# Sixteen chunks of each convolution fetched row by row by SyncE instead of gathered by GpSimd

## The edit

Sixteen chunks of each convolution (numbers 166, 245, 324, 404 and so on, up to 1348, most of them 80 apart, or one in five tiles) are no longer gathered by GpSimd. After its other work of each tile, SyncE issues 26 DMAs of one row each, at an address that it has loaded into a register from a table of source indices in SBUF, into one of two buffers of 128 rows. When 128 rows have landed and the ring slot is free, ScalarE copies the buffer into the slot. TensorE waits for that copy where it waited for the gather. The first attention lookups start four tiles later (`FIRST_LOOK`). The buffers and the indices lie in space that is free at that time.

```diff
-FIRST_LOOK = 12
+FIRST_LOOK = 16
+def released_at(e):
+    return next(j for j in range(NT) if LB[min(j + 1, NT - 1)] > e - RING)
+ROWS_PER_TILE = 26
+FIRST_ROWS, MARGIN = 1, 2
+LAST_AT = 85
+ROW_REGS = 8
+def row_chunks():
+    chunks = []
+    while True:
+        done = FIRST_ROWS + ceil((len(chunks) + 1) * P / ROWS_PER_TILE)
+        e = next((e for e in range(ET) if released_at(e) >= done + MARGIN), ET)
+        if e >= ET - RING or released_at(e) > LAST_AT:
+            return chunks
+        chunks.append(e)
...
+def chunk_wait(eng, s, c, e):
+    if e in BY_ROWS:
+        eng.wait_ge(s.copied, c * NROW + BY_ROWS.index(e) + 1)
+    else:
+        gather_wait(eng, s, pooled(c, e))
 def pool_conv(pool, t, s, a, c):
-    for u in range(c * ET, (c + 1) * ET):
+    for e in POOLED:
+        u = c * ET + e
         need = released(u - RING)
         if need > done:
             pool.wait_ge(s.agg, need)
             done = need
-        gather(pool, s, u, t.ring[:, (u + OFF) % RING, 0:w], table, t.srci[:, e:e + 1])
+        gather(pool, s, pooled(c, e), t.ring[:, (u + OFF) % RING, 0:w], table, t.srci[:, e:e + 1])
+def sp_rows(sp, t, s, c, j, table):
+    w = TW if c == 0 else D
+    first = (j - FIRST_ROWS) * ROWS_PER_TILE
+    for r in range(max(first, 0), min(first + ROWS_PER_TILE, NROW * P)):
+        m, p = divmod(r, P)
+        if p == 0:
+            if (c, m) == (0, 0):
+                sp.wait_ge(s.rowidx, 16)
+            elif (c, m) == (1, 0):
+                sp.wait_ge(s.bpread, 1)
+            elif m >= 2:
+                sp.wait_ge(s.copied, c * NROW + m - 1)
...
+        if p % ROW_REGS == 0:
+            sp.reg_load(t.row_regs, t.rowidx[m:m + 1, p:p + ROW_REGS])
+            t.row_at = [sp.snap(r, min_val=0, max_val=N - 1) for r in t.row_regs]
+        at = t.row_at[p % ROW_REGS]
+        sp.dma_start(row_buffer(t, c, m)[p:p + 1, 0:w], table[bass.ds(at, 1), :]).then_inc(s.rowdone[c][m % 2], 16)
+def act_rows(act, t, s, i, third):
+    c = i // NT
+    w = TW if c == 0 else D
+    for m, e in enumerate(BY_ROWS):
+        need = released(c * ET + e - RING)
+        if divmod(need - 1, NTH) == (i, third):
+            act.wait_ge(s.rowdone[c][m % 2], 16 * P * (m // 2 + 1))
+            act.wait_ge(s.agg, need)
+            act.copy(t.ring[:, (c * ET + e + OFF) % RING, 0:w], row_buffer(t, c, m)[:, 0:w]).then_inc(s.copied, 1)
 def pe_sums(pe, t, s, ps, i, between, tj):
-            gather_wait(pe, s, c * ET + seen)
+            chunk_wait(pe, s, c, seen)
 def act_fast(act, t, s, ps):
     for i in range(NT):
+        for third in range(NTH):
+            act_rows(act, t, s, i, third)
         act_sum(act, t, s, ps, i)
         act_hidden(act, t, s, ps, i)
 def act_fast2(act, t, s, ps):
...
+        act_rows(act, t, s, i + 1, 0)
         act_sum(act, t, s, ps, i)
         act_norm(act, t, s, ps, i - 1)
+        act_rows(act, t, s, i + 1, 1)
...
         act_turned(act, t, s, ps, i - 1, True)
+        act_rows(act, t, s, i + 1, 2)
 def sp_node_tiles(sp, t, s, a, c, table, fast):
     for i in range(c * NT, (c + 1) * NT):
...
+        if fast:
+            sp_rows(sp, t, s, c, j, table)
```

More of the change, by code:

```diff
@@ L123 @@
 SLOTS = lookup_slots()
+def released_at(e):
[12 more added lines that the diff above has]
+        chunks.append(e)
+BY_ROWS = row_chunks()
+NROW = len(BY_ROWS)
+POOLED = [e for e in range(ET) if e not in BY_ROWS]
+OWN_IDX = 64
+assert OWN_IDX + NROW <= P
 ACT_STATS = (0, 1, 2, 6, 7, 8)
@@ L201, in views @@
     t.bp = sb("bp", [P, D])
-    t.onesr = sb("onesr", [1, P])
+    ones = sb("onesr", [P, P])
+    t.onesr = ones[0:1, :]
+    t.rowidx = ones[OWN_IDX:OWN_IDX + NROW, :].bitcast(I32)
     t.onesc = sb("onesc", [P, 1])
@@ L299, in views @@
     assert o <= WORK, o
+    rows1, _ = take(t.G3.rearrange("p a b -> p (a b)"), 0, [2, TW])
+    t.rows = [[rows1[:, b, :] for b in range(2)], [t.bp[:, :], t.srci[:, 0:D].bitcast(F32)]]
+    t.rows_first = t.out[:, 0, :]
     t.attn = work[:, o - 2 * D - 2 * (D + 8):o - 2 * (D + 8)].rearrange("p (a b) -> p a b", b=D)
@@ L453, in semaphores @@
     s.given = sem("given")
+    s.rowidx = sem("rowidx")
+    s.rowdone = [[sem(f"rowdone{c}{b}") for b in range(2)] for c in range(2)]
+    s.copied = sem("copied")
+    s.bpread = sem("bpread")
     s.lo = sem("lo")
@@ L496, in sp_begin @@
     sp.dma_start(t.lbub[0:1], a.lbub).then_inc(s.lbub, 16)
+    sp.dma_start(t.rowidx, a.srcS).then_inc(s.rowidx, 16)
     sp.dma_start(t.iota[:, :], bcast_rows(a.iota, P)).then_inc(s.bias, 16)
@@ L958, in gather, with pooled @@
     pool.indirect_dma_start(out, None, table, bass.IndirectOffsetOnAxis(idx, 0)).then_inc(s.g[u % NSEM], 16)
+def pooled(c, e):
+    return c * len(POOLED) + POOLED.index(e)
+def chunk_wait(eng, s, c, e):
[3 more added lines that the diff above has]
+        gather_wait(eng, s, pooled(c, e))
 def read_upto(c, j, k):
@@ L986, in pool_conv, with row_buffer @@
             done = need
-        e = u - c * ET
-        gather(pool, s, u, t.ring[:, (u + OFF) % RING, 0:w], table, t.srci[:, e:e + 1])
+        gather(pool, s, pooled(c, e), t.ring[:, (u + OFF) % RING, 0:w], table, t.srci[:, e:e + 1])
+def row_buffer(t, c, m):
+    return t.rows_first if (c, m) == (1, 1) else t.rows[c][m % 2]
+def sp_rows(sp, t, s, c, j, table):
[10 more added lines that the diff above has]
+                sp.wait_ge(s.copied, c * NROW + m - 1)
+            if (c, m) == (1, 3):
+                for v in range(NSEM):
+                    gather_wait(sp, s, pooled(1, next(e for e in range(D, ET) if e in POOLED)) + v)
+        if p % ROW_REGS == 0:
[12 more added lines that the diff above has]
+            act.copy(t.ring[:, (c * ET + e + OFF) % RING, 0:w], row_buffer(t, c, m)[:, 0:w]).then_inc(s.copied, 1)
 def psum_iota(ps, b):
@@ L1034, in dve_hidden @@
         v.scalar_tensor_tensor(t.U, t.U, dj, t.b1[:, :], ALU.mult, ALU.add).then_inc(s.U, 1)
-        ch.did(v.tensor_tensor(t.X[:, j, :], t.X[:, j, :], t.bp[:, :], ALU.add))
+        added = v.tensor_tensor(t.X[:, j, :], t.X[:, j, :], t.bp[:, :], ALU.add)
+        if j < NT - 1:
+            ch.did(added)
+        else:
+            added.then_inc(s.bpread, 1)
         return
@@ L1050, in dve_norm @@
     v.wait_ge(s.Z2, n + 1)
+    v.wait_ge(s.bpread, 1)
     ch.sync()
@@ L1453, in sp_looks @@
         sp.wait_ge(s.lo, 16)
+        sp.wait_ge(s.copied, NROW + 2)
     for n, ph, q in SLOTS.get(j, []):
@@ L1594, in sp_node_tiles @@
     load(0)
+    if fast and c == 0:
+        t.row_regs = [sp.alloc_register(f"row{k}") for k in range(ROW_REGS)]
     for i in range(c * NT, (c + 1) * NT):
@@ L2243, in layout @@
         "srcT": tiles(np.concatenate([src, np.zeros_like(pad)])),
+        "srcS": np.ascontiguousarray(src[0:(ET - 1) * P].reshape(ET - 1, P)[BY_ROWS]),
         "dstT": parity(np.concatenate([dst, pad])),
@@ L2284 @@
     a.srcT = given("srcT")
+    a.srcS = given("srcS")
     a.dstT = given("dstT")
```

## The program it belongs to

```python
def _gcn_conv(h, W, b, src, dst, n):          # called twice; src, dst have self loops added
    h = h @ W
    deg = segment_sum(ones, dst); dinv = rsqrt(deg)
    msgs = h[src] * (dinv[src] * dinv[dst])[:, None]
    return segment_sum(msgs, dst) + b

h = relu(layernorm(x)) @ W_pre + b_pre
h = relu(_gcn_conv(h, W1, b1, src, dst, n))
h = relu(_gcn_conv(h, W2, b2, src, dst, n))
x = x + h @ W_post + b_post
h = relu(layernorm(x))
x = x + attention(h)       # per node: softmax over 4 heads, rows looked up by col[:n]
```

## Baseline

| | before |
|---|---|
| time, median of 3 runs | 4163.81 us (4160.72 to 4165.83) |
| the profiled execution's own time | 4162.75 us |
| its span | 4160.9 us |
| busy: TensorE / GpSimd / VectorE / ScalarE | 76% / 73% / 32% / 10% |
| granted TensorE clock, mean | 0.838 |

### One profiled run, no edit

One profiled execution on the slowest core, in us unless ns is written; L12 is line 12 of the kernel. 1 busy time (PEld: TensorE's weight loads), 2 busy tenths in 40 slices (PEclk: granted clock), 3 DMA queues, 4 the chain that ended last, 5 costly groups with the idle time before them and its releaser, 6 DMA issues.

```text
span 4160.9 us, 38773 instructions
## 1 busy us (share of the span) xinstructions
PE 3173.0 (76%) x12039; PEld 1988.5 (48%) x12039; DVE 1328.8 (32%) x2790; ACT 397.6 (10%) x1113; POOL 3028.7 (73%) x3173
## 2 busy tenths in 40 slices
PE   6578877877878777877877777777777777777776
PEld 5344444444444444443444454555445554555566
DVE  7222222222222222222222333332224444434556
ACT  7000000000000000000001101111111011110112
POOL 3677777777777777777767777777777777777773
PEclk9877787787777788788779989888999999999986
DMA  8544444444444444444434444443344444444454
GB/s 242 143 121 115 121 118 118 120 116 120 115 121 121 116 121 116 121 121 116 121 100 119 119 120 118 118 118 111 113 114 118 118 118 121 115 120 126 121 168 143
DMA packets 248751, 514.13 MB, mean 124 GB/s; under 512 B 62491, under 2 KB 141832, under 8 KB 248296
## 3 DMA queue, kind: packets, MB, share of 16 engines
q0 software_dynamic: 150048, 410.73, 35.7%
q1 hardware_dynamic: 98504, 100.82, 8.4%
HBM read 471.70 MB, written 39.64 MB: 123 GB/s over the span
## 4 chain that ended last, share of the span: by engine, by line
POOL 65%; issue 22%; PE 5%; DMA 4%; DVE 2%; ACT 1%; POOLq 0%; SPq 0%; DVEq 0%; ACTq 0%
POOL sb_big L958 65%; DMA sb_big<-T,sb_srci 3%; PE bank L1242 2%; PE bank L569 1%; PE bank L1719 0%; DMA T<-sb_big 0%; ACT sb_big L789 0%; DVE sb_big L1823 0%; DMA sb_work<-LO 0%; PE bank L1704 0%; POOLq L952 0%; PE bank L1168 0%; PE bank L1169 0%; DVE sb_looks L665 0%; DVE sb_big L855 0%
## 5 line engine op out<-in xcount | busy, mean ns | idle before, releaser
L958 POOL DMA_INDIRECT sb_big<-T,sb_srci x3126 | 2960.2, 947 | 986.8 <-issue 959.2
L1242 PE MATMUL bank<-sb_big 128*128 (+2 forms) x7056 | 2659.4, 487 | 891.3 <-DMA sb_big<-T,sb_srci 828.1
L1242 PEld LDWEIGHTS bank<-sb_big 128*128 128x128 f32 x7056 | 1370.4, 227 | 1931.8 <-issue 1781.5
L1019 DVE TENSOR_TENSOR sb_work<-bank,sb_work 128x257 f32<-128x257 f32 (+1 forms) x196 | 83.4, 426 | 1605.5 <-PE bank L1242 1605.3
L1006 DVE TENSOR_TENSOR sb_big<-bank,sb_win 128x2304 f32<-128x2304 f32 x196 | 501.3, 2558 | 6.7
L1072 ACT COPY sb_work<-bank 128x256 f32<-128x256 f32 x196 | 73.2, 373 | 1814.6 <-PE bank L1131 1814.6
L1042 DVE SCALAR_TENSOR_TENSOR sb_work<-bank,sb_dinv,sb_b 128x256 f32<-128x256 f32 x98 | 47.4, 484 | 513.5 <-PE bank L1169 513.5
L1052 DVE TENSOR_TENSOR sb_X<-sb_X,bank 128x256 f32<-128x256 f32 x98 | 41.2, 421 | 385.2 <-PE bank L1182 385.2
L1130 PE MATMUL bank<-sb_ident,sb_work 128*128 128x128 f32 x392 | 120.7, 308 | 20.8 <-DVE sb_work L1042 14.4
L1131 PE MATMUL bank<-sb_ident,sb_work 128*128 128x128 f32 x392 | 119.1, 304 | 0.0
L1109 ACT COPY sb_work<-bank 128x256 f32<-128x256 f32 x98 | 36.6, 374 | 812.9 <-PE bank L1131 812.9
(11 more groups left out here) (199 smaller groups left out, 1740.7 us busy)
## 6 DMA issues: line engine op xcount, KB each, us to landing
sb_big<-T,sb_srci POOLq DMA_INDIRECT x3126, 2.8
sb_work<-T SPq DMA_DIRECT2D x49, 257.0 KB
T<-sb_work SPq DMA_DIRECT2D x49, 256.0 KB, 2.3
sb_work<-T SPq DMA_DIRECT2D x49, 256.0 KB
sb_X<-x SPq DMA_DIRECT2D x13, 896.0 KB, 11.0
out<-sb_X SPq DMA_DIRECT2D x9, 1024.0 KB
T<-sb_big SPq DMA_DIRECT2D x10, 899.5 KB, 12.2
sb_looks<-LO SPq DMA_DIRECT2D x23, 256.0 KB, 3.6
```

The source lines that it names most:

```text
L958: pool.indirect_dma_start(out, None, table, bass.IndirectOffsetOnAxis(idx, 0)).then_inc(s.g[u % NSEM], 16)
L1019: v.tensor_tensor(t.Y[:, b, 0:w], ps.A[b][:, 0:w], t.self[:, b, 0:w], ALU.add).then_inc(s.Y, 1)
L1242: mm = pe.matmul(ps.A[b][:, 0:w], t.S[:, b * K + k, :], rhs, start=(k == 0), stop=(k == K - 1))
```

## Expected

The prediction took GpSimd's gathers, 1.256 us each, to bound both convolutions. 4163.8 us, less 40.2 for 32 gathers left out, plus 3 for small frictions, gave 4126.6, say 4127 us, with a range of 4117 to 4172.

## Measured

Faster: a run takes 0.97% less time than it did.

| | before | after |
|---|---|---|
| time, median of 6 runs each | 4163.17 us | 4122.02 us (4118.81 to 4125.27) |
| ratio, with 95% interval | | 0.9903 (0.9890 to 0.9916) |
| the profiled execution's own time / its span | 4162.75 / 4160.9 us | 4120.66 / 4118.8 us |
| busy: TensorE / GpSimd / VectorE / ScalarE | 76% / 73% / 32% / 10% | 76% / 73% / 32% / 10% |
| granted TensorE clock, mean | 0.838 | 0.845 |

A forecast was written before the change was run, and what follows sets the result against it.

The forecast's parts named there:

- The bound: GpSimd's gathers set the pace of both convolutions at 1.256 us each; TensorE follows, with GpSimd waiting only 13.1 us for it.
- The removal: 16 gathers fewer in each convolution, 32 in all, worth 32 x 1.256 = 40.2 us.
- TensorE's slack: TensorE works about 237 us in 300 in the first convolution, 303 in 400 in the second, enough slack to follow.
- The additions: 3 us added for small frictions: SyncE's transfers beside the gathers, and a longer program.
- ScalarE's copies: 32 copies of about 0.4 us each on ScalarE, 10% busy, well ahead of TensorE's use, should end no wait.
- SyncE as the way to slower: 26 rows a tile leave SyncE 0.77 us each; longer rows delay its loads and stores; chance of slower 0.18.
- price for a late SyncE: At 0.9 us a row, SyncE needs 23.4 us a tile; some 79 tiles per convolution stretch 3.3 us: about 4645.

## Looking back

### Why the prediction was right

**The bound.** It said that GpSimd's gathers are the chain of both convolutions, with a step of 1.256 us, and that TensorE follows. This is what the runs show. With the 32 gathers left out and nothing in their place, the kernel took 4116.8 us against 4157.2 us for the kernel before on the same chip. That is the main cause of the outcome: 32 steps fewer on GpSimd, 40.4 us. With 16 gathers replaced instead of 32, the gain was 20.6 us. TensorE's clock is not the cause: 19 executions of the kernel before had mean granted clocks from 0.819 to 0.839, and those with the highest were not the fastest.

What gave it away in the trace before were two waits side by side. TensorE waited 833.6 us for gathers and GpSimd 13.1 us for TensorE. TensorE's busy share (76%) was above GpSimd's (73%) in the same profile, and would have named the wrong engine. In GpSimd's case 0.30 us between two gathers counts as idle, though nothing but the next issue fills it. The Trainium skill ("Perfetto Trace Analysis", DMA Instruction — SWDGE (GPSIMD)) says that the profiler's window of a DMA of GpSimd ends when the descriptors are generated, and not when the data has moved. The trace agrees: a gather is busy for 0.946 us and lands after 2.8 us.

**The removal.** It reckoned 32 x 1.256 = 40.2 us; measured alone, 40.4 us. The 1.256 us are a mean that holds a pause of 14.3 us between the two convolutions. Within a convolution the step is 1.25 us, and 32 of these are 40.0 us, so the difference is too small to matter here.

**TensorE's slack.** It said that TensorE has room to follow. It took the 303 us in 400 of the second convolution for TensorE's work, but that is GpSimd's busy time in that stretch; TensorE's is 305 us. The conclusion holds: in the changed kernel TensorE still waited 835.5 us for gathers.

**The additions.** It set 3 us for the small transfers beside the gathers and the longer program, from no row. The runs neither show nor exclude this term. With all additions kept and all gathers put back, the kernel took 4159.9 us against 4157.2 us (ratio 1.0003, 0.9994 to 1.0013, which is 2.5 us less to 5.4 us more). The gathers' mean stayed at 946 to 947 ns and their landing at 2.8 us beside 4096 transfers of 1 KB. The forecast of 4127 us was 5 us over the 4122.0 us measured. These 3 us are the larger part of that, and 1 us is a gain of 41.15 us where 40.2 us had been reckoned.

**ScalarE's copies.** It said that they would end no wait. They took 0.39 to 0.41 us each, 32 times, and in the trace of the changed kernel no engine's wait ended with one of them.

**SyncE as the way to slower.** It gave SyncE 0.77 us a row and knew only that an issue at a fixed address took 0.32 to 0.36 us. That a row with its register work would stay under 0.77 us was a guess, held at 0.18 for slower, and the guess came good. A row took 0.53 us: 0.41 us from one issue to the next and about 1 us more per eight rows for loading the registers. 26 rows are 14 us of a tile of 20 us, and SyncE's own waits, 25% of its time, leave about 5 us a tile. So some 0.2 us more a row would have used up the slack (an estimate: 5 us over 26 rows). The danger was real and not far: with each row cut into two transfers, so that a row took 0.95 us, the kernel needed 4969.3 us.

The prediction's price for a late SyncE (4645 us at 0.9 us a row) counts 26 rows a tile and nothing else. Reckoned in the same way for 0.95 us, it gives 24.7 us a tile and some 4850 us, about 120 us below what was measured. The step it left out is SyncE's other work: from 1313.2 to 1675.7 us, fourteen tiles of the kernel with two transfers a row took 25.9 us each (from the starts of seven pairs' loads), 1.2 us more than the rows. With 25.9 us for each of 158 tiles the same sum gives 5040 us, now above 4969.3 us. Where these 70 us went, no run shows.

### What to carry to other kernels

Where one engine's instructions form an unbroken chain of equal steps, each step taken off it is worth its length from start to start, idle gap included, as long as the engines behind it can follow. Here 32 steps of 1.25 us gave 40.4 us, and 16 of them 20.6 us. How many more could go before TensorE sets the pace no run shows. Look for an engine that others wait for and that waits for none. Work moved off the chain may be dear where it lands: one gather of GpSimd takes 1.256 us for 128 rows, and SyncE took 128 x 0.53 = 68 us for the same rows, over fifty times as much, and still the time fell, because SyncE had stood idle. Before doing this, reckon the helper's whole load in the period of the chain (here 14 us of rows in 20 us a tile, and 15 us with its other work and its short gaps, as it waited for the remaining quarter), with everything else it must deliver in that period, since past that limit it becomes the chain itself and costs hundreds of microseconds where it had brought forty.

### What the runs showed of the hardware that was not expected

- The issue of one row by SyncE at a register address is recorded with 228 ns for 1 KB, the load of a whole pair of tiles at a fixed address with 360 ns for 257 KB in the kernel before. The two differ in size and in the kind of address, and no run separates these; a row's half of 0.5 KB took 228 ns as well. Start to start a row is 0.41 us. Loading eight registers from SBUF is recorded as one TENSOR_LOAD, with 0.79 us at the median of 512 in the kernel with two transfers a row. The Trainium skill ("DMA: Bandwidth & Descriptors", Latency and other measured facts) gives about 600 ns as the floor of one `tensor_load`; the 0.79 us for eight registers lie above it.
- The loads at fixed addresses of the same queue become longer while rows are fetched at register addresses. They took 410 ns at the median in the changed kernel and with all additions kept beside all gathers, and 360 ns before and with the rows left out. With half of the chunks, where the first convolution's rows end at 956 us, the trace has both (up to 970 us, then from 970 to 2100 us):

```profile
L1696 SPq DMA_DIRECT2D sb_work<-T x22: 382/409/413, 120.1 to 968.8; - x22
```

```profile
L1696 SPq DMA_DIRECT2D sb_work<-T x28: 367/368/380, 1010.3 to 2081.0; - x28
```

No run shows the mechanism of this, and no cost of it could be measured.

- Instruction traffic grew from 84 to 188 packets on one queue (0.69 to 1.54 MB), with 52080 instructions instead of 38773, without a cost that could be measured.
